# Attention maxima begun inside the projection, mixing stage reordered, values products in two halves

## The edit

The projection keeps five of the eight banks (0 to 3 and 7). From its fourth tile on, two chunks of the first unit's maxima follow each of eight of the eleven groups of a tile, 80 chunks in all; 12 of the 92 stay after the projection. The first unit's keys and queries are loaded before the third tile's stores, the small product of two weights (f1) moves from the fourth tile to the third, and the copies of `vx` go from VectorE to ScalarE. In attention the values product of a full block, other than a half's first, is made as two halves of 256 queries, with the third share of the block's maxima between them. In the mixing stage the mean moves behind the eighth hidden block, the reciprocals of the softmax sums move to other places in VectorE's queue, and the last multiplication of the norm goes to GpSimd. The diff, cut to its core:

```diff
-PROJ += [None] * (-len(PROJ) % 8)
-PROJ_PLAN = BankPlan([n and "dve" for n in PROJ], len(PROJ))
+PROJ_BANKS = (0, 1, 2, 3, 7)
+EARLY_FROM, EARLY_SLOTS = 3, range(1, 9)
+PROJ_SLOTS = len(PROJ)
+PROJ += [None] * (-len(PROJ) % len(PROJ_BANKS))
+PROJ_PLAN = BankPlan([n and ("act" if n.startswith("vx") else "dve") for n in PROJ], len(PROJ), len(PROJ_BANKS), PROJ_BANKS)
...
-        out += [("r", i, m) for m in range(KD)] + hidden(i + 1, 5, 6) + [("mean", i, 0)] + hidden(i + 1, 7)
+        out += [("r", i, m) for m in range(KD)] + hidden(i + 1, 5, 6, 7) + [("mean", i, 0)]
...
-TURN_FIRST = len(MAX_CHUNKS[0]) + 3
-assert TURN_FIRST < MAX_START
+EARLY = {}
+for _i in range(EARLY_FROM, NT):
+    for _s in EARLY_SLOTS:
+        _e = 2 * len(EARLY)
+        EARLY[(_i, _s)] = (_e, _e + 1)
+EARLY_END = 2 * len(EARLY)
+assert len(MAX_CHUNKS[0]) < EARLY_END <= MAX_START and not any(pair_cut(a) for a, _ in EARLY.values())
...
-        f1_ps = [ps[:, PROJ.index(name), :] for name in ("kx1", "z", "vx0", "vx1")]
+        f1_ps = [ps[:, 4 + n % MAX_BANKS, :] for n in range(KD * FF // TILE)]
...
-                    store_tile(b, half, False)
+                    store_tile(b, half, False, first_unit=b * HALVES + half == EARLY_FROM - 1)
-                store_tile(B - 1, half, half == HALVES - 1, first_unit=half == 0)
+                store_tile(B - 1, half, half == HALVES - 1)
+            def store_neg(u, ti, par):
...
-                for dst, src in ((o_in, o_tiles), (l_in, l_tiles)):
-                    sp.dma_start(dst, tile(src, i)).then_inc(ol_loaded, 16)
+                sp.dma_start(o_in, tile(o_tiles, i)).then_inc(o_loaded, 16)
+            def load_l(i):
+                sp.dma_start(l_in, tile(l_tiles, i)).then_inc(l_loaded, 16)
+                sp.wait_ge(o_step, i)
+                load_l(i)
...
+                pool.wait_ge(o_loaded, 16 * (i + 1))
+            def normalise_x(i):
+                pool.wait_ge(rstd_done, i + 1)
+                pool.wait_ge(x1_stored, 16 * (i + 1))
+                for m in range(KD):
+                    nc.gpsimd.tensor_tensor(x1[:, m, :], dev[:, m, :], rstd[:, :], ALU.mult).then_inc(x1_done, 1)
+            normalise_o(1)
+            for i in range(NT):
+                if i:
+                    normalise_x(i - 1)
+                if i + 2 < NT:
+                    normalise_o(i + 2)
+            normalise_x(NT - 1)
...
                             mm = nc.tensor.matmul(ps[:, plan.bank(slot), at], w, x, start=k == 0, stop=k == len(terms) - 1)
                     mm.then_inc(proj_ready, 1)
+                    for e in EARLY.get((i, slot), ()):
+                        if e == 0:
+                            pe.wait_ge(unit_loaded[0], 16 * N_UNIT)
+                            pe.wait_ge(f1_copied, KD * FF // TILE)
+                        max_entry(0, 0, e)
                 def by_feature(name, w, src, outs=KD, n=KD):
                     for m in range(outs):
...
-                    after(i, plan, done, PROJ.index("vx1"))
+                        if n >= MAX_BANKS:
+                            pe.wait_ge(f1_copied, n - MAX_BANKS + 1)
+            after(NT - 1, plan, done, PROJ.index("vx1"))
-            def max_entry(cycle, par, e):
-                pe.wait_ge(max_taken, MAX_UNIT * cycle + e + 1)
...
                     pe.wait_ge(exp_done, EXP_UNIT * u + 2 * b + 2)
                 if s == 0:
                     pe.wait_ge(o_copied, HALVES * u + ti + 1)
-                for hl in range(GROUP):
-                    p_t = probs[:, (2 * b + hl // PAIR) % NP_SLOTS, hl % PAIR, first:TILE]
-                    mm = nc.tensor.matmul(po_ps[VW * hl:VW * (hl + 1), first:TILE], v_aug[par][:, k, VW * hl:VW * (hl + 1)], p_t,
-                                          start=s == 0, stop=s == len(EXP_BLOCKS[ti]) - 1)
+                cuts = [0, FAST, TILE] if s and first == 0 else [first, TILE]
+                for n, (at, upto) in enumerate(zip(cuts, cuts[1:])):
+                    if n:
+                        between()
+                    for hl in range(GROUP):
+                        p_t = probs[:, (2 * b + hl // PAIR) % NP_SLOTS, hl % PAIR, at:upto]
+                        mm = nc.tensor.matmul(po_ps[VW * hl:VW * (hl + 1), at:upto], v_aug[par][:, k, VW * hl:VW * (hl + 1)], p_t,
+                                              start=s == 0, stop=s == len(EXP_BLOCKS[ti]) - 1)
                 mm.then_inc(pv_done, 1)
+                if len(cuts) == 2:
+                    between()
             def unit(u, v, par, last):
...
-                    values(u, par, b)
-                    maxima(b, 2)
-            pe.sem_inc(negT_ready, 1)
+                    values(u, par, b, lambda: maxima(b, 2))
-            pe.wait_ge(unit_loaded[0], 16 * N_UNIT)
-            for e in range(MAX_START):
+            turn_max(None, 0)
+            for e in range(EARLY_END, MAX_START):
-                if e == TURN_FIRST:
-                    turn_max(None, 0)
...
+                stored("vx")
+                for pair in range(2):
+                    nc.scalar.copy(vx_st[:, :, 2 * pair:2 * pair + 2, :],
+                                   psum(f"vx{pair}").rearrange("p (t g c) -> p g t c", t=2, g=HEADS // GROUP)).then_inc(proj_act, 1)
-                    act.wait_ge(proj_ready, PROJ_PLAN.ready(i, PROJ.index("vx1")))
...
-            max_half(0, 0)
+                def early(name):
+                    for e in EARLY.get((i, PROJ.index(name)), ()):
+                        max_chunk(0, e)
...
+                    nc.vector.tensor_tensor(dst[1], psum(name) if src is None else src, dst[0].bitcast(F32), ALU.subtract).then_inc(proj_dve, 1)
+                    early(name)
...
+                early("vx0")
+                early("vx1")
+                if more:
+                    cut_x(i + 1)
...
+            for u in range(UNITS):
+                for e in range(0 if u else EARLY_END, MAX_UNIT):
+                    max_chunk(u, e)
...
+                if i:
+                    dve.wait_ge(x1_done, KD * i)
-            def normalise(i):
-                dve.wait_ge(x1_stored, 16 * (i + 1))
-                dve.wait_ge(rstd_done, i + 1)
-                for m in range(KD):
-                    nc.vector.tensor_tensor(x1[:, m, :], dev[:, m, :], rstd[:, :], ALU.mult).then_inc(x1_done, 1)
...
-                    if i + 1 < NT and 2 <= m < 2 + L_PIECES:
-                        invert_sums(i + 1, m - 2)
+                    if i == 0 and 2 <= m < 2 + L_PIECES:
+                        invert_sums(1, m - 2)
+                    if 0 < i < NT - 1 and m in (1, 5):
+                        invert_sums(i + 1, 2 + m // 4)
-                    if i and m == KD - 1:
-                        normalise(i - 1)
+                    if i + 2 < NT:
+                        invert_sums(i + 2, m)
...
-            normalise(NT - 1)
```

More of the change, by code:

```diff
@@ L59, with __init__ @@
 class BankPlan:
-    def __init__(self, owners, slots, banks=8):
-        self.owners, self.banks = owners, banks
+    def __init__(self, owners, slots, banks=8, names=None):
+        self.owners, self.banks, self.names = owners, banks, names or range(banks)
         assert slots % banks == 0 and len(owners) == slots
@@ L73, in bank @@
     def bank(self, slot):
-        return slot % self.banks
+        return self.names[slot % self.banks]
     def ready(self, i, slot):
@@ L551, in build @@
         L_PIECES = 4
-        F1_AFTER = 3
+        F1_AFTER = EARLY_FROM - 1
         block = ctx.enter_context(nc.Block())
@@ L656, in store_tile @@
                     sp.dma_start(rows(k_dram[part], P + T + at), kx_st[part][:, :, :].bitcast(F32)).then_inc(proj_stored["kx"], 16)
-                sp.wait_ge(proj_dve, PROJ_PLAN.read_out(i, PROJ.index("vx1"))[1])
+                sp.wait_ge(proj_act, PROJ_PLAN.read_out(i, PROJ.index("vx1"))[1])
                 sp.dma_start(*heads_of(vx_st, b, 1 + T // P + at // P)).then_inc(proj_stored["vx"], 16)
@@ L694, in _ @@
                 for half in range(HALVES):
-                    store_tile(b, half, False)
+                    store_tile(b, half, False, first_unit=b * HALVES + half == EARLY_FROM - 1)
             for half in range(HALVES):
-                store_tile(B - 1, half, half == HALVES - 1, first_unit=half == 0)
+                store_tile(B - 1, half, half == HALVES - 1)
+            def store_neg(u, ti, par):
+                sp.wait_ge(negT_copied, HALVES * u + ti + 2)
+                for hl in range(GROUP):
+                    first = HEAD_ROWS * (hl % 2) + CONST
+                    sp.dma_start(q_stack[par][first:first + COMB + 1:COMB, hl // 2, ti * TILE:(ti + 1) * TILE].bitcast(F32),
+                                 neg_row[2 * hl:2 * hl + 2, :].bitcast(F32)).then_inc(neg_stored[ti], 16)
+            store_neg(0, 0, 0)
             for n in N_PROJ:
@@ L749, in unit @@
                     sp.wait_ge(o_stored[0], 16 + 16 * N_O * (UNITS - 1))
+                    load_l(0)
                     load_o(0)
@@ L927, in _ @@
```

(86 more changed lines are left out.)

12 lines of the change are left out of this document (2 added, 10 removed).

## The computation

```python
qkv = x @ Wqkv.T
(pf, _), _ = jax.lax.scan(step, (params0, mom0), (Kc, Vc))      # memory trained on K, V
mem_tok = _mem_read(Q, pf)
tokens = jnp.concatenate([persistent, mem_tok, x], axis=1)
q, k, v = heads(tokens @ Wqkv_attn.T)
scores = jnp.where(causal, q @ k.T / sqrt(dh), -1e9)
o = softmax(scores) @ v
y = gelu((o @ Wo.T) @ ffW1.T + ffb1) @ ffW2.T + ffb2
out = y[:, NPERSIST + Tt:, :]
x = layernorm(x + out * _mem_read((out @ Wqkv.T)[..., :D], pf))
h = silu(lin(x, w1)) * lin(x, w2)
x = layernorm(x + lin(gelu(lin(gelu(lin(h, h1)), h2)), w3))
```

## Where the time went without the edit

| what | before |
|---|---|
| TensorE matmuls busy (PE) | 2416.5 us, 92% |
| VectorE busy (DVE) | 1665.0 us, 63% |
| ScalarE busy (ACT) | 1470.6 us, 56% |
| first and last start of the projection's first low part (q, 16 of them, two in each of eight tiles) | 219.0 and 327.2 us |
| 330 to 350 us: PE busy, DVE busy, granted clock | 15.73 us, 15.68 us, 0.61 |
| 350 to 370 us | 18.12 us, 18.47 us, 0.50 |
| 370 to 400 us | 26.42 us, 21.94 us, 0.50 |
| 600 to 700 us, in attention | 92.10 us, 81.88 us, 1.00 |
| 1800 to 1850 us, in the mixing stage | 40.26 us, 32.03 us, 0.86 |

### One profiled run, no edit

The page is one execution under the profiler, slowest core; times in us unless marked ns, Lnnn a source line. Parts: engine busy times, 40 slices in busy tenths (PEclk is TensorE's granted clock), DMA queues, the critical chain, the costliest instruction groups (busy, mean ns, idle before and its releaser), DMA issues. The chain is left out here.

```text
span 2638.2 us, 36389 instructions
## 1 busy us (share of the span) xinstructions
PE 2416.5 (92%) x13046; PEld 1439.8 (55%) x13046; DVE 1665.0 (63%) x3268; ACT 1470.6 (56%) x1905; POOL 221.2 (8%) x316
## 2 busy tenths in 40 slices
PE   7898989999999999999999999888879999999998
PEld 4557743333333333333333333655658888888886
DVE  3555587888888888888888884666542343323432
ACT  3434307667667667667667678555643444434442
POOL 5220000110010110010110012000000000000000
PEclk9999959999999999999999999988989999999999
DMA  4558840111001111011111001211150000000000
GB/s 168 204 213 307 317 170 5 56 53 54 26 35 56 56 53 54 26 35 56 56 53 54 27 34 48 83 59 48 40 188 4 25 24 24 8 16 24 24 16 8
DMA packets 80327, 185.22 MB, mean 70 GB/s; under 512 B 11506, under 2 KB 31474, under 8 KB 73458
## 3 DMA queue, kind: packets, MB, share of 16 engines
q1 hardware_dynamic: 80180, 183.32, 19.9%
HBM read 106.72 MB, written 76.04 MB: 69 GB/s over the span
## 5 line engine op out<-in xcount | busy, mean ns | idle before, releaser
L1472 ACT ACTIVATE probs<-ps 128x1024 f32<-128x1024 f32 (+3 forms) x960 | 847.6, 936 | 336.3 <-PE ps L1141 336.0
L1806 DVE TENSOR_REDUCE cmax<-ps 128x1 f32<-128x512 f32 (+4 forms) x1408 | 726.9, 569 | 139.6 <-PE ps L1104 135.4
L1104 PE MATMUL ps<-k_stack,q_stack 64*128 64x512 f32 (+4 forms) x1920 | 618.4, 449 | 90.6 <-DVE cmax L1803 66.2
L1104 PEld LDWEIGHTS ps<-k_stack,q_stack 64*128 64x128 f32 x1920 | 285.5, 188 | 614.1 <-DVE cmax L1806 397.7
L1161 PE MATMUL ps<-probs,v_aug 128*32 128x512 f32 (+3 forms) x3840 | 471.1, 563 | 0.1
L1803 DVE CUSTOM_DVE_ANT_0 masked<-ps,mask_qk 128x512 bf16<-128x512 f32 x512 | 332.7, 688 | 70.0 <-PE ps L1104 69.4
L1141 PE MATMUL ps<-q_stack,k_stack 64*128 64x512 f32 (+2 forms) x1920 | 327.6, 393 | 14.5 <-ACT neg_row L1462 8.1
L1278 PE MATMUL ps<-a_hi,ffw_rest 128*128 128x512 f32 x640 | 252.0, 394 | 0.3 <-PEq L1305 0.3
L1278 PE MATMUL ps<-a_lo,ffw_rest 128*128 128x512 f32 x640 | 249.1, 389 | 0.0
L1624 ACT ACTIVATE full<-ps,cols 128x512 f32<-128x512 f32 x128 | 88.1, 688 | 281.9 <-PE ps L1278 281.9
L1141 PEld LDWEIGHTS ps<-q_stack,k_stack 64*128 64x128 f32 x1920 | 187.8, 186 | 80.0 <-ACT probs L1472 39.9
(11 more groups left out here) (219 smaller groups left out, 2671.3 us busy)
## 6 DMA issues: line engine op xcount, KB each, us to landing
k_stack<-k_hi SPq DMA_DIRECT2D x32, 544.0 KB
ffw_in<-ffw SPq DMA_DIRECT2D x8, 1408.0 KB, 8.7
ffw_hi<-ffw_hi_st SPq DMA_DIRECT2D x8, 1408.0 KB, 4.8
ffw_lo<-ffw_lo_st SPq DMA_DIRECT2D x8, 1408.0 KB, 5.7
k_stack<-k_lo SPq DMA_DIRECT2D x16, 544.0 KB
v_in<-v_rows SPq DMA_DIRECT2D x16, 544.0 KB, 7.1
q_stack<-q_hi SPq DMA_DIRECT2D x32, 256.0 KB
ffw_rest<-ffw_hi SPq DMA_DIRECT2D x2, 4096.0 KB, 19.2
```

The source lines that it names most:

```text
L1104: nc.tensor.matmul(chunk_ps[(ti, m)][:, 0:w], q_stack[par][rows, hl // 2, q0:q0 + P], k_stack[par][rows, hl // 2, first:first + w], start= ...
L1472: nc.scalar.activation(probs[:, n % NP_SLOTS, :, first:TILE], score_ps(b, pair)[:, :, first:TILE], ACT.Exp, scale=SCALE).then_inc(exp_done, 1)
L1806: nc.vector.tensor_reduce(dst, chunk, AX.X, ALU.max).then_inc(max_taken, 1)
```

## A guess before measuring

The prediction took each of three stages as bounded differently: VectorE before attention, matmuls in mixing, TensorE against idle time in attention. Terms of -17, -28 and 0 us led to 2598 us, range 2568 to 2627.

## Timing with the edit

Change in run time: -1.7%.

The kernel takes 2597.61 us (2595.38 to 2598.01, four runs), where the kernel before took 2641.18 us in the same comparison: a ratio of 0.9832, with a 95% interval from 0.9819 to 0.9844. Five places that both traces have divide the gain. All numbers are us; the first five rows are starts.

What follows compares the result with a forecast made beforehand.

Steps and rivals of the forecast that it cites:

- -17 for the start of attention: Between projection and attention: about 46 us removed, some 23 given back, about 5 added, net about -17 us.
- -28 for the mixing stage: Mixing stage: covering the mean's wait for the residual gains 3.5 us for each of eight tiles, -28 us.
- 0 for attention: Attention: spreading the maxima wins back about as much idle time as halving the values product costs; 0, within 20 us.
- 46 less 23 less 5: Start of attention: 46 us from eighty moved maxima, 23 given back over five projection tiles, 5 for transpose and store.
- the 5.2 of the forecast: Mixing stage: moving three reciprocals of 1.75 us from ahead of the residual removes 5.2 us of the mean's 6.45 us wait.
- the eighth hidden block would fill 1.7 us of the mean's wait: Mixing stage: the eighth hidden block fills 1.7 us, which with the moved reciprocals' 5.2 us covers the mean's wait.
- some 27 us of matmuls in a tile leave 3.5 us to gain: Mixing stage: tiles are bounded by about 27 us of matmuls, so 3.5 us is counted for each of eight tiles.
- each split product 0.14 us, 49 us in all: Attention: two halves cost 1.14 us against about 1.0 whole; 352 split blocks at 0.14 us cost 49 us.
- the 23 of the forecast: Projection: VectorE work of about 17 us, nearly serial with matmuls, makes tiles 20 us; some 23 us given back over five.
- The charge of 5 us for the transpose of the negated maxima: Start of attention: transpose and store of the negated maxima, hidden before, add about 5 us.
- base of 15.5 us a tile: Projection: tiles were taken as 15.5 us apart before the change, each carrying about 9 us of VectorE work.
- The way to a slower time that the forecast named: Attention: the split costs 49 us with nothing won back and a stalled projection, ending near 2665 us; slower 0.05.

## Looking back

### Why the total came out as predicted and its terms did not

The change gained 44 us, and the forecast was 44 us; but of its three terms, -17 for the start of attention, -28 for the mixing stage and 0 for attention, the traces show -8.0, -23.1 and -13.3. Three errors cancelled: that the total hit is luck. (The first term's own parts, 46 less 23 less 5, make 18 and not 17.)

**The main cause of the gain: three moves, each shown by the run that takes it back alone.** The kernel took 2597.61 us, ratio 0.9832 to the kernel before. With the values product whole again it took 2620.15 us (0.9926), with none of the maxima in the projection 2616.98 us (0.9906), with the reciprocals of the softmax sums back in their old place 2612.09 us (0.9895). A fourth move lost time: with the mean put back the kernel took 2582.53 us (0.9781). By stages, the mixing stage gained most.

**The mixing stage (-23.1 us): the reciprocals moved away from the front of the residual.** That step held, at a smaller size: 3.3 us of the wait instead of the 5.2 of the forecast. With only the reciprocals put back the mean's matmuls waited 4.72 us for the residual instead of 1.44, a steady tile took 36.0 us instead of 34.1, and the stage 279.9 us instead of 267.4. Even so the stage was 10.6 us shorter than before, by the other moves. With the reciprocals in their new place, the last multiplication on GpSimd and the mean where it was before, the stage gains 34.0 us (290.5 to 256.5). How much of that is GpSimd's multiplication was not separated.

**The step that failed there: that the eighth hidden block would fill 1.7 us of the mean's wait for nothing, and that the wait would then be covered.** The wait was 6.45 us before the change, 1.44 with the block ahead of the mean and 2.28 without, so the block covered 0.84 us and left the rest. And it delays what follows the mean: the subtraction of the mean, the squares and the variance. VectorE's queue follows TensorE's order of groups, so with the mean behind the eighth block the subtraction also stands behind the cut of the next tile's attention output, which waits for a multiplication on GpSimd and a cast on ScalarE. With only the mean put back the kernel took 2582.53 us, ratio 0.9781 against 0.9832 for the whole change, intervals apart. After the change the subtraction starts 7.3 us behind the mean and the variance waits 2.33 us for the squares, after which its four matmuls take 3.68 us; with the mean put back the subtraction starts 2.67 us behind the mean, the variance waits for nothing and takes 1.88 us, and the granted clock of a tile is 1.00 (the upper level, 2.4 GHz) instead of 0.95. So moving the mean took back about 11 us of what the rest gave. A wait that was removed at one place came back one link further down the chain.

**A second step there did not follow: that some 27 us of matmuls in a tile leave 3.5 us to gain.** A steady tile took 37.5 us before, 34.1 after and 31.1 with the mean put back. No run came near 27 us, so that bound was not tested. The 3.5 us per tile of the forecast fits 3.4 us measured, but not by its reason: there was room for 6.4, and the moved mean used up the rest.

**Attention: what the place between the halves wins back was mis-sized.** The forecast charged each split product 0.14 us, 49 us in all, and let the spread of the maxima win back the same, so 0, within 20 either way. The 13.3 us lie inside that, but as a difference of larger terms. With the product whole the attention stretch is 1262.7 us, with maxima between the halves 1240.8: the split won 21.9 us more than it cost. With both halves made one behind the other and the maxima after them, sixteen matmuls of 256 columns took 1.00 us, as eight of 512 columns did, the stretch was 1263.6 us and the kernel took 2622.70 us against 2620.15 with the product whole. So the cut by itself costs next to nothing and wins nothing. With other work between, each half took the 0.57 us that the forecast had; what that costs was not measured apart from what it wins. What it wins is a wait: between 432 and 1580 us TensorE waited 70.1 us for VectorE's masked maxima with the product whole, 70.0 with the halves together and 7.0 with maxima between them. The windows of the attention stage show both engines fuller. Whole product, then the change (PE, PEld, DVE, ACT, POOL busy, clock, DMA share, GB/s):

```profile
432.00:1580.00 1148.00, 1049.66 (x7019) 441.35 (x7019) 948.44 (x2274) 791.84 (x926) 106.04 (x242) 1.00 0.13 45
```

```profile
432.00:1580.00 1148.00, 1124.61 (x9749) 496.29 (x9748) 970.01 (x2316) 807.59 (x944) 117.85 (x251) 1.00 0.14 47
```

VectorE goes from 948.44 to 970.01 us busy in the same time: more of its work fits in. TensorE's busy time rises by 75 us. The halves by themselves do not make that (1050.42 us with both together), so it comes with the alternation of halves and chunks; how much of it is work, and how much the modelled ends of pipelined matmuls, is not shown. Against the kernel before, attention gained only 13.3 us, because the kernel with whole products is 8.6 us slower there than the kernel before with the same order of instructions. A VectorE maximum that starts 0.36 us later at each of 22 places accounts for 7.9 us of it in the trace; what delays it stays open.

**The projection: the removal was right, what it costs was mis-sized.** The forecast removed 46 us and gave 28 back; the traces show 45.9 removed, and the projection's last reading 37.9 us later. With none of the maxima in the projection, but the five banks and the other moves kept, that reading came at 349.2 us, between 337.1 before and 375.0 after. So the eighty maxima cost 25.8 us, near the 23 of the forecast, and the term put at nothing is the 12.1 us that the projection takes longer without any maximum in it. The charge of 5 us for the transpose of the negated maxima did not show beside the 45.9.

The reason given for the 23 us did not hold either. It was VectorE's work, nearly serial with the matmuls; but in a tile with maxima of 21.52 us VectorE was busy 15.87 us and TensorE 18.74, of which the sixteen chunks are 4.87. Without maxima TensorE was busy 14.35 of 17.03 us. Both tiles leave it 2.7 to 2.8 us idle (at a granted clock of 1.00 with maxima and 0.90 without): the tile grew by about the chunks' time on TensorE, which the forecast did not count. This is read from the traces; no run tested it. Nor was its base of 15.5 us a tile an undisturbed one: it is the mean of seven intervals with two of 19.4 and 19.7 us among them, and the others are about 13.8.

In a tile without maxima the longer time comes through the banks. With five banks the first group waits 2.68 us for VectorE's reading of the last group of the tile before, and the matmuls behind the wait run slowly (1.91 us for four instead of 1.09); such a tile takes 17.0 us. With that last group put into another bank the kernel took 2590.52 us and the projection's last reading came at 371.6 us instead of 375.0; the last group itself then waited 2.11 us. With the copies of `vx` back on VectorE the kernel took 2591.46 us, but the reading came at 374.4, and a wait of 2.19 us remained. In four other kernels with the changed projection it came at 376.6 to 378.9 us, so one trace does not settle differences of this size. How the 12.1 us divide among the banks, the copies and the other moves stays open.

The way to a slower time that the forecast named, the price of the split with nothing won back, did not come: attention got faster, and the run with both halves together, in which nothing is won back, lost 0.9 us of the stretch to the product made whole.

### What to carry to other kernels

When work is put into a wait, follow the chain behind it: a filler ahead of a reduction delays everything that hangs on its result, and where one list orders several engines it moves their queues too. So the next wait on that chain has to be looked for before the first is called covered. Price a cut and the place that it opens apart: here the cut alone changed nothing, and the gain was the wait that the work in between took away. When work is moved into another stage, count it on every engine that does a part of it. And when a stage gives up banks, look first at which group reuses the bank of the group that is read last.

### What the runs showed of the hardware that was not expected

- Two subtractions on VectorE with both inputs in SBUF took 3.42 us (1801.20) while GpSimd multiplied two SBUF tiles (1801.37, 2.71 us); alone one takes 0.69. They are not what delays the subtraction of the mean there, as the cut behind them still waited 0.57 us for ScalarE. With the mean put back the subtraction of the mean, with one input in PSUM, ran at its usual 1.27 us for two beside GpSimd's 2.73 us. The Trainium skill, GPSIMD Engine Reference, section "8. Key points", says that GpSimd shares its SBUF interfaces with VectorE and contends with VectorE instructions that have two SBUF inputs; the trace agrees, with these numbers.
- Cutting a product of 512 columns into two of 256, made back to back with the same weights loaded twice, took the same 1.00 us.
- Two programs with the same order of instructions on TensorE and VectorE in the attention units differ by 8.6 us there, of which 7.9 lie at 22 starts of VectorE, each 0.36 us later.
